# Context projection in four jobs of up to four tiles instead of seven of up to two

**Profile.** The page is one execution under the profiler, slowest core; times in us unless marked ns, Lnnn a source line. Parts: engine busy times, 40 slices in busy tenths (PEclk is TensorE's granted clock), DMA queues, the critical chain, the costliest instruction groups (busy, mean ns, idle before and its releaser), DMA issues. The chain is left out here.

```text
span 4161.8 us, 83372 instructions
## 1 busy us (share of the span) xinstructions
PE 3376.8 (81%) x28035; PEld 2228.0 (54%) x28035; DVE 3036.1 (73%) x8156; ACT 2088.1 (50%) x4339; POOL 1399.7 (34%) x937
## 2 busy tenths in 40 slices
PE   0888888888888887888888888888889898886476
PEld 0555555555555555555555565555555566563243
DVE  5787887878687877778687877778687877775322
ACT  1455554555455554555455554555445555553222
POOL 1233342334333432334233433334333433333501
PEclk9899999999999998999999998999999999997699
DMA  5000000000000000000000000000000000001312
GB/s 191 5 4 7 4 19 17 6 7 14 23 4 7 14 9 20 7 4 14 23 6 7 12 22 7 7 4 14 23 6 7 14 9 6 7 9 59 125 32 64
DMA packets 44202, 87.17 MB, mean 21 GB/s; under 512 B 4576, under 2 KB 28512, under 8 KB 42208
## 3 DMA queue, kind: packets, MB, share of 16 engines
q1 hardware_dynamic: 42208, 77.01, 5.5%
q0 software_dynamic: 1536, 4.20, 0.3%
HBM read 68.86 MB, written 12.34 MB: 20 GB/s over the span
## 5 line engine op out<-in xcount | busy, mean ns | idle before, releaser
L991 POOL TENSOR_TENSOR p_lo<-p_f,p_hi 128x512 f16<-128x512 f32 x448 | 576.7, 1287 | 1790.2 <-ACT p_hi L664 1790.2
L556 PE MATMUL o_ps<-v_hi,p_hi 128*128 128x129 f16 (+1 forms) x3840 | 751.1, 230 | 5.6 <-DVE p_lo L873 2.9
L558 PE MATMUL o_ps<-v_hi,p_lo 128*128 128x129 f16 (+1 forms) x3840 | 749.6, 230 | 0.0
L557 PE MATMUL o_ps<-v_lo,p_hi 128*128 128x128 f16 (+1 forms) x3840 | 748.4, 229 | 0.0
L663 ACT ACTIVATE p_f<-score 128x512 f32<-128x512 f32 (+1 forms) x960 | 573.6, 598 | 282.3 <-PE score L537 268.2
L664 ACT ACTIVATE p_hi<-score 128x512 f16<-128x512 f32 (+1 forms) x960 | 579.0, 603 | 0.0
L815 DVE TENSOR_REDUCE mx<-work 128x1 f32<-128x802 f32 x512 | 489.3, 987 | 88.7 <-PE work L483 86.5
L464 PE MATMUL work<-wkv_hi,ctx_hi 128*128 128x256 f16 (+3 forms) x1664 | 462.6, 278 | 1.3 <-DVE v_lo L784 1.1
L464 PE MATMUL work<-wkv_lo,ctx_hi 128*128 128x256 f16 (+3 forms) x1664 | 458.7, 276 | 0.0
L464 PE MATMUL work<-wkv_hi,ctx_lo 128*128 128x256 f16 (+3 forms) x1664 | 458.2, 275 | 0.0
L556 PEld LDWEIGHTS o_ps<-v_hi,p_hi 128*128 128x128 f16 (+1 forms) x3840 | 395.6, 103 | 43.6 <-issue 3.9
(11 more groups left out here) (242 smaller groups left out, 7012.0 us busy)
## 6 DMA issues: line engine op xcount, KB each, us to landing
smooth<-inv_smooth SPq DMA_DIRECT2D x64, 256.0 KB, 3.3
ctx_in<-in_ctxT SPq DMA_DIRECT2D x16, 800.5 KB, 4.4
e_stage<-in_w_gu SPq DMA_DIRECT2D x18, 512.0 KB, 4.6
w_stage<-in_w_self SPq DMA_DIRECT2D x6, 1024.0 KB, 8.7
e_stage<-in_w_dn SPq DMA_DIRECT2D x9, 512.0 KB, 4.7
w_stage<-in_w_proj SPq DMA_DIRECT2D x4, 1024.0 KB, 7.7
x_slots<-v_lo SPq DMA_DIRECT2D x1, 2944.0 KB, 11.1
e_xb<-x_slots SPq DMA_DIRECT2D x23, 128.0 KB, 2.2
```

What stands on the lines that cost most here:

```text
L556: nc.tensor.matmul(o, ph, v_hi[0:r, ap, k, :], start=first and j in (0, 3), stop=False, skip_group_check=True)
L557: nc.tensor.matmul(o[:, 0:D], ph, v_lo[0:r, ap, k, :], start=False, stop=False, skip_group_check=True)
L558: last = nc.tensor.matmul(o, pl, v_hi[0:r, ap, k, :], start=False, stop=final, skip_group_check=True)
L991: nc.gpsimd.tensor_tensor(p_lo[0:r, m % RING, :], p_f[0:r, m % RING, :], p_hi[0:r, m % RING, :], ALU.subtract).then_inc(plo_pool, 1)
```

**Starting point.**

- time, median of 3 runs: 4168.24 us (4166.81 to 4171.22)
- the profiled execution's own time: 4163.55 us
- its span: 4161.8 us
- TensorE matmuls (PE) busy: 3376.8 us, 81%
- VectorE (DVE) busy: 3036.1 us, 73%
- ScalarE (ACT) busy: 2088.1 us, 50%
- GpSimd (POOL) busy: 1399.7 us, 34%
- mean granted TensorE clock: 0.921 of full speed
- PE, ACT, DVE in 2400 to 2860 us: 394.80, 248.49 and 359.96 us of 460

**Computes.**

```python
q  = _ln(linear(ln_out, wq),  qln_w, qln_b)        # (b, 256, 8 groups, 2 heads, 128)
k  = _ln(linear(ln_out, wk),  kln_w, kln_b)        # (b, 256, 8, 128)
v  = linear(ln_out, wv)
core = _gqa(q, k, v)
qx = _ln(linear(ln_out, wqx), qxln_w, qxln_b)
kvx = jnp.einsum('bsi,oi->bso', cond, w_kv_x)      # cond: (8, 1601, 256)
kx, vx = jnp.split(kvx, 2, axis=-1)
kx = _ln(kx.reshape(b, 1601, g, d), kxln_w, kxln_b)
xout = _gqa(qx, kx, vx.reshape(b, 1601, g, d))
```

**Patch.** The context projection is cut into jobs of 4, 4, 4 and 1 tiles. Before they were six of 2 and one of 1. They stand in steps 0, 2, 3 and 4, and SP1 has step 1 alone. A full job now fills its slot (4 x 256 values). The chain `norm_self` is made in the jobs 1 and 2, behind their own `v_lo` and `bn_stats`. A round has 22 jobs and no longer 25.

```diff
-STEP_JOBS = {0: ["SP0", "KV0"], 1: ["SP1", "KV1"], 2: ["KV2", "KV3"], 3: ["KV4", "KV5"], 4: ["KV6", "OT"], 5: ["ST0"],
+STEP_JOBS = {0: ["SP0", "KV0"], 1: ["SP1"], 2: ["KV1"], 3: ["KV2"], 4: ["KV3", "OT"], 5: ["ST0"],
              6: ["ST1", "KT0"], 7: ["MS0"], 8: ["MS1", "KT1"], 9: ["MX0", "MX1"], 10: ["NS", "MX2", "MX3"],
...
-PREP_JOBS = 25
+PREP_JOBS = 22
 ROW_JOBS = G * (PREP_JOBS + 1) + 4
-KV_TILES = [(2 * j, 2) for j in range(CT // 2)] + [(CT - 1, 1)]
+KV_TILES = [(4 * j, 4) for j in range(CT // 4)] + [(CT - 1, 1)]
...
-        NORM_JOBS = (3, 4)
+        NORM_JOBS = (1, 2)
```

**After the run.** Slower: a run takes 0.51% more time than it did.

The changed kernel takes 4189.45 us (median of 5 runs, 4183.26 to 4195.44), the kernel before 4167.9 us in the same series. The ratio is 1.0051, with a 95% interval of 1.0036 to 1.0065: slower by 0.5%, some 22 us, or a third of a microsecond as a mean over the 64 rounds. The profiled execution has a span of 4184.0 us, with a mean granted TensorE clock of 0.924.

What follows compares the result with a forecast made beforehand. It took TensorE as the busiest engine in each round, its one regular long wait being VectorE's doing. Of 1.3 us gained at ST0 it kept 0.6 us a round, 38 us over 63 rounds, giving 4130 us, range 4075 to 4182.

Steps and rivals of the forecast that it cites:

- The long wait of TensorE at OT: OT's wait for its work slot, 228.5 us in 59 visible cases, should nearly vanish and move to ST0.
- The norm chain: Its half in step 3 was to end at 2541.8, before 2539.46; ST0 to go at 2542.1, before 2543.40.
- the sum: Chain delay: about 1.5 us waiting for ScalarE to copy four tiles, plus about 0.8 us for doubled v_lo and statistics.
- A gain of 0.6 us a round: What was kept of the 1.3 us gained at ST0; over 63 rounds 38 us.
- the 0.7 us that the forecast took off: Part of ST0's 1.3 us lost again, with VectorE about 1.5 us later at the second norms and next p_lo.
- the strongest way to slower: Step 0's four-tile job delays output rounding and later VectorE work; chain another 2 us late, 0.5 us a round lost, 4200 us.
- Merged copies: Fewer, larger copies save a few tenths of a microsecond on engines that don't bound the round.

**Why the prediction was wrong.**

The forecast was 4130 us, a gain; measured were 4189.45 us, a loss of 0.5%. The main cause of the loss is step 0 of each round, where one job now projects four context tiles and no longer two. In VectorE's order that job stands ahead of the rounding of the last group's outputs. The rounding starts 2.1 us later, GpSimd's sum over the rounded values ends 2.1 us later, VectorE has to wait for that sum before it drains the output accumulator (51.8 us in 59 visible rounds), and TensorE waits for the drain (40.3 us in 60). With the rounding put ahead of that job the changed kernel took 4135.86 us, 54 us less; the same move in the kernel before changed nothing (4167.64 us, for 4167.45). Without the step-0 half of the change the kernel took 4127.33 us.

Point by point, with OT for the job that transposes the last group's outputs and ST0 for the one that transposes the first normalized queries and keys:

- The long wait of TensorE at OT was to nearly vanish and to move to ST0. So it did. It vanished at OT, and 220.6 us of waiting stand at ST0, for 228.5 before.
- The norm chain, VectorE's small steps whose result ST0 reads, was to end 2.3 us later, and ST0 to start 1.3 us earlier. In a round of the same place in its row the chain ended 2.6 us later and ST0 started 1.2 us earlier. That the numbers agree is luck, as two errors cancelled. Of the chain's delay 0.9 us came from step 0, which the sum left out, and the part that the sum did hold was 1.7 us and not 2.3: without the step-0 half the chain ended 23.7 us into the round, for 22.0 before, and ST0 started 2.1 us earlier.
- A gain of 0.6 us a round, 38 us in all, was to be left. With only steps 2 and 3 changed 40 us were measured (4167.12 to 4127.33 us). That total is right in part by luck too: ST0 gained 2.1 us in the round shown and not 1.3, so that more was lost behind it than the 0.7 us that the forecast took off.
- The step that failed: the sum held steps 2 and 3 alone and put step 0 at nothing. The four-tile job in step 0 was named as the strongest way to slower, but only through a chain that ends another 2 us late, and not through the drain. Its 4200 us lie near the measured time by luck: the chain ended 0.3 us later than forecast, not 2. The delay of the rounding follows from the order of the work. Behind two more tiles of matmuls and two longer copies on ScalarE the `v_lo` of that job starts 1.4 us later into the round, it takes 0.28 us more, and its statistics 0.38 us more: 2.1 us. In the kernel before GpSimd's sum ended 8.5 us into a round and VectorE came to drain at 9.0 (2642.09 in the round from 2633.10 on), which is 0.5 us of slack. The drain ended at 10.4 and TensorE came for it at 11.4, another 1.0. Of 2.1 us some 0.6 are left over, which is the wait seen (0.58 us in the round shown, 0.67 in the mean). The whole term is 62 us (4189.45 - 4127.33), or 1.0 us a round, as VectorE's work behind the drain is late as well.
- Alone, with the chain as before, the step-0 half costs 33 us (4200.17 - 4167.12). The two halves don't add up: -40 and +33 would make -7, and +22 was measured. No run isolates the reason; the traces point at one. Ahead of its casts behind ST0 and its twin for the second 128 tokens VectorE idled for 139.5 us in the kernel before and for 150.7 with only step 0 changed, but for 27.2 with only steps 2 and 3 changed and 29.9 in the changed kernel. With the late chain there is little idle time left there to take up a delay.
- Merged copies were to save a few tenths of a microsecond on engines that don't bound the round. ScalarE is busy 52 us less over the span, and the time rose all the same.

One rule of the kind that a reader may try here: when an engine waits, look for the chain that ends late and give it an earlier place. With the norm chain's second half put ahead of the copy-out in step 3, the changed kernel took 4199.11 us, 10 us more: the chain then ended about as early as before the change, but held the slot that OT needs, and 212.8 us of waiting stood there again.

The clock did not make the loss. Behind its waits of some 4 us TensorE often comes out with the granted clock at 0.50, its lower level of 1.2 GHz, but not always. Before, that fell on OT, whose eight transposes took over 0.8 us in 40 of the 57 rounds seen (1.04 us in the round shown). In the changed kernel OT takes 0.61 us in all of them and ST0 pays: over 1.0 us in 35 of 57 rounds, for 20 of 57 before (1.32 and 0.76 us in the rounds shown). With only steps 2 and 3 changed, ST0 took 0.76 us in the round shown although TensorE had waited 3.55 us. The stretch behind ST0 in the changed kernel:

```profile
2677.60:2682.00 4.40, 4.34 (x21) 2.75 (x21) 3.80 (x20) 3.12 (x7) 0.47 (x1) 0.50 0.00 0
2682.00:2686.00 4.00, 4.00 (x30) 3.26 (x29) 2.75 (x4) 2.61 (x5) 2.71 (x2) 0.78 0.02 4
```

Its columns are the stretch, its length, the busy time of PE, PEld, DVE, ACT and POOL, the granted clock, and the DMA share and rate. The Trainium skill ("TensorE: Matmul & The Clock Gate", section "Why this matters for your kernels") says that idle gaps between bursts of matmuls bring the lower rate back; these rows agree, with 0.50 behind a wait of 3.69 us, while the ST0 of 0.76 us behind 3.55 us is an exception. In the profiled executions, from 400 to 3840 us, the mean granted clock is 0.926 in the kernel before and with only step 0 changed, and 0.931 in the changed kernel and with only steps 2 and 3 changed. So the step-0 half, which makes the loss, leaves the clock as it was. The late chain comes with a little more clock: those means stand for 508 and 474 us at the lower level, and the difference of 34 us at half the speed is worth 17 us at most, by my estimate, of the 40 that this half gains.

**What to carry to other kernels.**

When jobs are merged, list for each step what stands behind the bigger job in every engine's own order, and price its delay against the slack of whoever waits for it. The row to look for is not a wait but two ends close together, here GpSimd's sum at 8.5 us and the drain at 9.0. Work that some other engine is to take over goes ahead of a job that first has to be waited for (here 54 us in the changed kernel, and nothing in the kernel before, where the work was in time anyway); and a change in several places is best timed in its parts, as one half here was worth 40 us and the other lost 62.

**What the runs showed of the hardware.**

Five identical normalizations on VectorE (128x128 f32) take 2.97 us together, although a single one takes 0.33 us in the median and 2.00 at most (290 records of the kernel before between 400 and 3800 us). In the round shown of the changed kernel GpSimd starts its scaling of `raw_k` 0.04 us ahead of them:

```profile
2674.32 1.90 POOL L1000 TENSOR_TENSOR raw_k<-raw_k,rstd 128x1024 f32<-128x1024 f32 x1 [1.53 <-DVE rstd L145]
```

In the kernel before, the first of the five ran from 2652.08 to 2654.02 and GpSimd's instruction from 2652.05 to 2653.95; the other four were through at 2655.05. Both are set off by the same `rstd`. The coincidence is the same before and after, so it bears on the length of the chain and not on this change; no run took the two apart. The Trainium skill ("GPSIMD Engine Reference", section "Specifications") says that GpSimd's interfaces to SBUF are shared with VectorE and names contention with some of its instructions; the trace agrees with that as far as it goes, in that 2.97 us stand where five times 0.33 would be 1.7.
